# One more wait for the previous group's landing ahead of every second group of gathers

## The chip, the cores and the metric

The kernel runs on one core of one Trainium2 chip. The metric is the device time of one execution in microseconds. Engines: PE is TensorE (PEld its weight loads), DVE is VectorE, ACT is ScalarE, POOL is GpSimd, SP is SyncE; a "q" behind a name is that engine's sequencer.

## What is computed

Two graph networks, one after the other, over the same graph of 6250 nodes and 100,000 edges sorted by destination. Destinations are drawn as `6250 * u ** 2`, so low-numbered nodes have many edges and high-numbered ones few. Cut to what matters:

```
# four graph convolutions (with self loops), widths 128, 256, 256, 128
h = x @ W; msg = h[src] * dinv[src] * dinv[dst]; c = segment_sum(msg, dst) + b
h = elu(layernorm(c * sigmoid(a)))            # not after the fourth
# two attention layers, 8 heads
att = einsum(q[dst], k[src]) / scale; ex = exp(clip(att))
aggr = segment_sum(v[src] * ex, dst) / segment_sum(ex, dst)
x = x + aggr @ Wo + bo;  x = x + gelu(layernorm(x) @ W1 + b1) @ W2 + b2
```

## The kernel before

Nodes are cut into 49 tiles of 128, edges into columns of 128 edges (one a partition), and four columns make a group (`GC = 4`). Six passes `p` = 0 to 5 run over the edges: four convolutions (`CONVS = 4`) and two attention layers. In a pass, POOL gathers for each column the 128 source rows from a table in HBM into one slot of `ring`, by an indirect DMA (L1391). `ring` has 28 slots, seven groups (`RG = 7`), so that one lap is 28 gathers. The rows are 512 bytes wide in p = 0 and 3 and 1 KB in p = 1, 2, 4 and 5.

Order on POOL, in `gather_lap`: for each group `q` of the lap it waits until the group's slots are free (`groups_freed`), then issues the four gathers; each counts 16 on its own semaphore `landed[j]` when its rows have landed. Ahead of the groups with odd q there is one wait more, on `landed[q * GC - 2]`, which is the third gather of the group before. At `q == RG // 2` the index columns of the next lap are copied to `idx_stage` (L1376).

SP waits for all four `landed` of a group and passes it on as `group_landed` (L1304 in the convolutions, L1331 to L1333 in attention, where it also loads the group's destinations as `dst_row`). Consumers:

- Convolutions: PE multiplies each group with 0/1 masks and sums in PSUM (L1853); DVE builds the masks (L788) and counts the freed groups (L838, L828). The ten tiles with the most edges (five pairs) aren't gathered. They use a dense matrix read from HBM (L1835). A pass has five rounds, each of one dense pair followed by four gathered pairs; the gathered tiles are 10 to 48, and the number of groups in a round falls from 31 in the first to 14 real ones in the last. A pass gathers 448 columns, 16 laps.
- Attention: PE spreads the queries (L1777), DVE multiplies them with the gathered keys (L990, once a group), reduces and clips, ACT takes the exponential (L1502), DVE scales the values (L1005), PE sums (L1787). ACT counts the freed group after L1005 (L1506). A pass gathers 784 columns, 196 groups, 28 laps. All 49 tiles are gathered, from the one with 28 groups down to those with two or three.

At the end of a pass POOL waits until the next table is written; the next pass starts with an empty ring.

Of the kernel before, what the change touches and what calls it, by code (L numbers as in the profile page):

```python
# [55 lines left out]
def build_gnn(nc, w, out):  # L56
# [84 lines left out]
    with ExitStack() as ctx:  # L141
# [1198 lines left out]
        def _(pool):  # L1340
# [33 lines left out]
            def stage(half, col):  # L1374

                pool.tensor_copy(idx_stage[:, half, :], src_idx[:, bass.ds(col, RING)]).then_inc(idx_staged, 1)  # L1376

            def gather_lap(p, lap, half, staged, ahead_col):

                for q in range(RG):  # L1380
                    if q == 0:
                        pool.wait_ge(idx_staged, staged + 1)
                        pool.sem_inc(staging_seen, 1)

                    if q % 2 == 1:
                        pool.wait_ge(landed[q * GC - 2], lap * 16 + 16)
                        pool.sem_inc(slots_seen, 1)
                    pool.wait_ge(groups_freed, lap * RG + q + 1)
                    pool.sem_inc(slots_seen, 1)
                    for j in range(q * GC, (q + 1) * GC):  # L1390
                        pool.indirect_dma_start(  # L1391
                            ring[:, j, 0:WIDTH[p]], None, tables[p][:, :],
                            bass.IndirectOffsetOnAxis(ap=idx_stage[:, half, j:j + 1], axis=0),
                        ).then_inc(landed[j], 16)
                    if q == RG // 2:


                        pool.wait_ge(group_landed, lap * RG + 1)
                        pool.sem_inc(staging_seen, 1)
                        stage(1 - half, ahead_col)  # L1400
# [6 lines left out]
            for p in range(CONVS):  # L1407


                pool.wait_ge(rows_written, 16 * stores_before(p))  # L1410
                if p > 0:
                    pool.sem_inc(groups_freed, 2)
                    pool.wait_ge(idx_staged, p * (2 * laps + 1))
                    pool.sem_inc(staging_seen, 1)
                stage(0, lap_col(0))
                with pool.Fori(0, laps) as two:
                    for half in range(2):
                        lap = two * 2 + half
                        gather_lap(p, p * 2 * laps + lap, half, p * (2 * laps + 1) + lap, lap_col(lap + 1))
            for p in range(CONVS, PASSES):  # L1420


                pool.wait_ge(rows_written, 16 * stores_before(p))
                if p == CONVS:
                    pool.sem_inc(groups_freed, 2)
                before = CONVS * (2 * laps + 1) + (p - CONVS) * (LAPS * sweeps + 1)
                pool.wait_ge(idx_staged, before)
                pool.sem_inc(staging_seen, 1)
                stage(0, 0)
                with pool.Fori(0, sweeps) as s:  # L1430
                    with pool.Fori(0, LAPS // 2) as two:
                        for half in range(2):
                            lap = two * 2 + half
                            gather_lap(p, CONVS * 2 * laps + ((p - CONVS) * sweeps + s) * LAPS + lap, half,
                                       before + s * LAPS + lap, (lap + 1) * RING)
# [664 lines left out]
```

## Time and profile before

| | us |
|---|---|
| median of 3 runs | 6945.87 (6944.21 to 6949.85) |
| the profiled execution's own time | 6944.21 |
| its span in the profile | 6942.4 |
| PE busy | 4951.7 (71%) |
| DVE busy | 3877.4 (56%) |
| POOL busy | 3361.6 (48%) |
| mean granted TensorE clock | 0.822 |

The span runs from the first to the last instruction of the profiled execution, and a busy share is an average over passes with different limits. Windows in the rows below are microseconds from the span's start. The passes' gathers lie at 820 to 1585 (p = 0), 1623 to 2402, 2441 to 3245, 3289 to 3950, 3976 to 5345 and 5451 to 6842 (p = 5). A row of a wait view reads: engine, tile and line that stood idle, what ended the idle time, then microseconds in total, times, and the longest.

### The profile page before, as it was taken

The page shows a single profiled execution, that of the slowest core. Times are in us where ns is not written, and L with a number is a line of the kernel's source. Part 1 is how long each engine was busy: PE and PEld are TensorE (multiplying, and loading weights), DVE is VectorE, ACT ScalarE, POOL GpSimd, SP SyncE. Part 2 cuts the span into 40 slices and gives each one's busy share as a digit, 9 for nine tenths or more (in the row PEclk, how much of TensorE's full clock was granted, in tenths as well). Part 3 has the DMA queues.
Part 4 walks back from the last instruction along what each step waited for, and adds up shares of the span by engine and source line. Part 5 has one row for each costly group of instructions (what it writes and reads, how often), then busy time and mean ns, then how long its engine had stood idle before and what let it go on. Part 6 is the DMA issues. An engine that isn't in the chain of part 4 may idle for free.

```text
span 6942.4 us, 114357 instructions
## 1 busy us (share of the span) xinstructions
PE 4951.7 (71%) x25539; PEld 3756.3 (54%) x25540; DVE 3877.4 (56%) x10619; ACT 678.0 (10%) x1598; POOL 3361.6 (48%) x3512
## 2 busy tenths in 40 slices
PE   2677756777788878887577666777777666676766
PEld 1111355555666666676465544555666445565655
DVE  8644355663344423444245566677666567666665
ACT  0011100000000000000001100111122100111111
POOL 0000176554555465553666566665443366654441
PEclk9755667667999989998688788898888888888887
DMA  1011323323443343332333244443332244433331
GB/s 48 19 56 59 129 67 94 92 83 103 121 124 121 103 123 116 117 114 84 96 120 104 87 129 128 130 128 109 102 97 86 87 131 128 130 111 102 93 90 48
DMA packets 308014, 695.45 MB, mean 100 GB/s; under 512 B 68843, under 2 KB 118116, under 8 KB 306526
## 3 DMA queue, kind: packets, MB, share of 16 engines
q0 software_dynamic: 146944, 381.90, 19.7%
q10 hardware_dynamic: 94612, 196.31, 8.4%
q1 hardware_dynamic: 66250, 114.82, 5.5%
q8 instruction: 88, 1.44, 0.1%
q14 instruction: 120, 0.98, 0.0%
HBM read 624.93 MB, written 67.83 MB: 100 GB/s over the span
## 4 chain that ended last, share of the span: by engine, by line
PE 34%; DVE 20%; issue 16%; POOL 10%; DVEq 8%; DMA 8%; ACT 2%; SPq 0%; POOLq 0%; ACTq 0%
POOL ring L1391 10%; PE acc_ps L1853 8%; PE acc_ps L1835 8%; DMA ring<-rows,idx_stage 6%; PE q_ps L1777 4%; PE acc_ps L1787 3%; PE bank L1889 2%; DVE wide L990 2%; DVE dots L993 2%; DVE even_rows L582 2%; DVE masks L808 1%; PE bank L2028 1%; DVEq L710 1%; DVEq L466 1%; DVE masks L788 1%
## 5 line engine op out<-in xcount | busy, mean ns | idle before, releaser
L1391 POOL DMA_INDIRECT ring<-rows,idx_stage x3360 | 3323.9, 989 | 2290.7 <-issue 910.9
L1853 PE MATMUL acc_ps<-ring,masks 128*128 x4800 | 1140.7, 398 | 573.7 <-DVE masks L788 323.2
L1853 PEld LDWEIGHTS acc_ps<-ring,masks 128*128 128x128 f32 x4800 | 919.1, 240 | 769.3 <-issue 691.1
L1777 PE MATMUL q_ps<-odd_rows,conv_only 128*128 (+1 forms) x3904 | 728.1, 352 | 657.1 <-DVE conv_only L796 649.9
L788 DVE SCALAR_TENSOR_TENSOR masks<-dst_f,neg_first,lane 128x256 f32<-128x256 f32 x1200 | 545.0, 483 | 989.6 <-PE acc_ps L1853 819.9
L1777 PEld LDWEIGHTS q_ps<-odd_rows,conv_only 128*128 128x128 f32 x3904 | 643.4, 253 | 726.6 <-issue 722.5
L1787 PE MATMUL acc_ps<-msg,masks 128*128 x3904 | 630.7, 311 | 192.4 <-DVE msg L1005 192.3
L1787 PEld LDWEIGHTS acc_ps<-msg,masks 128*128 128x128 f32 x3904 | 576.0, 217 | 321.1 <-issue 312.7
L1376 POOL COPY idx_stage<-src_idx 128x28 int32 (+1 forms) x126 | 31.6, 251 | 1184.8 <-DVE bias_part L727 811.7
L808 DVE SCALAR_TENSOR_TENSOR masks<-dst_f,neg_first,lane 128x512 f32<-128x512 f32 x488 | 366.8, 752 | 244.4 <-PE acc_ps L1787 234.9
L796 DVE TENSOR_SCALAR conv_only<-conv_only,node_id 128x512 f32 x488 | 244.0, 500 | 371.4 <-SPq L1333 191.5
L1758 PE MATMUL q_ps<-bias_rows,zeros_bf 128*128 128x512 bf16 x1450 | 423.1, 430 | 0.0
L710 DVE TENSOR_SCALAR ring<-ring 128x784 f16 x434 | 184.1, 424 | 316.1 <-PE q_ps L1748 113.0
L1005 DVE TENSOR_TENSOR msg<-ring,msg x392 | 271.0, 691 | 72.9 <-ACT msg L1502 71.5
L993 DVE TENSOR_REDUCE dots<-wide 128x32 f32<-128x512 f32 x392 | 269.0, 686 | 13.4
L990 DVE TENSOR_TENSOR wide<-q_ps,ring 128x512 f32 x392 | 270.4, 690 | 6.8 <-PE q_ps L1777 2.0
L582 DVE TENSOR_TENSOR even_rows<-lane_bf,even_rows 128x1024 bf16<-128x1024 bf16 x196 | 242.8, 1239 | 49.2 <-PE bank L1713 39.8
L889 DVE TENSOR_SCALAR rows<-acc_ps,dinv 128x256 f32<-128x256 f32 (+1 forms) x147 | 64.1, 436 | 364.4 <-PE q_ps L1762 298.3
L1502 ACT ACTIVATE msg<-logits 128x32 f32 x392 | 89.1, 227 | 1616.3 <-DVE logits L1001 1616.3
L1758 PEld LDWEIGHTS q_ps<-bias_rows,zeros_bf 128*128 128x128 bf16 x1450 | 158.3, 109 | 138.8 <-issue 52.3
L1713 PE MATMUL bank<-even_rows 128*128 128x49 bf16 x1568 | 91.2, 210 | 191.6 <-DVE even_rows L584 191.5
L1661 ACT ACTIVATE wide<-q_ps 128x512 f32<-128x512 f32 (+2 forms) x75 | 38.9, 519 | 1831.6 <-PE q_ps L1762 1831.6
(278 smaller groups left out, 6199.0 us busy)
## 6 DMA issues: line engine op xcount, KB each, us to landing
conv_only<-dst_rows SPq DMA_DIRECT2D x394, 256.0 KB, 3.3
ring<-rows,idx_stage POOLq DMA_INDIRECT x3360, 2.8
adjacency<-odd_rows ACTq DMA_DIRECT2D x10, 3136.0 KB, 8.8
conv_only<-adjacency ACTq DMA_DIRECT2D x70, 384.0 KB, 4.4
msg<-adjacency ACTq DMA_DIRECT2D x60, 384.0 KB
wide<-adjacency ACTq DMA_DIRECT2D x60, 384.0 KB
turn_b<-adjacency ACTq DMA_DIRECT2D x60, 384.0 KB, 4.5
part<-adjacency ACTq DMA_DIRECT2D x30, 448.0 KB
```

The lines of the kernel that those rows point to most:

```text
L582: vec.tensor_tensor(one_lo[:, j0:j1, :], lane_bf[:, :].unsqueeze(1).broadcast_to([P, k, P]), lo_f[:, e, bass.ds(b * HC + j0, k)].unsqueeze ...
L788: return vec.scalar_tensor_tensor(out=to, in0=dst_f[:, bass.ds(col + 2 * h, 2)].unsqueeze(2).broadcast_to([P, 2, P]), scalar=neg_first[:, ...
L808: vec.scalar_tensor_tensor(out=masks[:, u, :, :], in0=dst_f[:, bass.ds(col, GC)].unsqueeze(2).broadcast_to([P, GC, P]), scalar=neg_first[: ...
L990: vec.tensor_tensor(qk[:, :, :], q_ps[:, k, :].rearrange("p a (c f) -> p (a c) f", f=D), ring[:, bass.ds(slot, GC), 0:D], ALU.mult).then_i ...
L993: vec.tensor_reduce(dots[:, :, :], qk[:, :, :].rearrange("p c (h d) -> p c h d", h=H), AX_X, ALU.add).then_inc(edge_step, 1)
L1005: vec.tensor_tensor(msg[:, k, :, 0:D].rearrange("p a c (h d) -> p (a c) h d", h=H), ring[:, bass.ds(slot, GC), D:KV].rearrange("p c (h d) ...
L1391: pool.indirect_dma_start(ring[:, j, 0:WIDTH[p]], None, tables[p][:, :], bass.IndirectOffsetOnAxis(ap=idx_stage[:, half, j:j + 1], axis=0) ...
L1758: pe.matmul(bank, zeros_bf[:, :], bias_rows[:, 0:512], start=True, stop=True)
L1777: ins = pe.matmul(to, mask_t[:, u, j, :], q_rows[:, bass.ds(t + u, 1), :].rearrange("p a f -> p (a f)"), start=u == 0, stop=u == nxt)
L1787: ins = pe.matmul(acc(t, 0, MSG), masks[:, u, j, :], msg[:, bass.ds(g & 1, 1), j, :].rearrange("p a m -> p (a m)"), start=False, stop=fina ...
L1835: ins = pe.matmul(to, parts(p)[q % PART_RING][:, r * P:(r + 1) * P], rows_in[p][:, k, 0:WIDTH[p]], start=False, stop=k == TILES - 1)
L1853: ins = pe.matmul(to, masks[:, u, j, :], rhs, start=False, stop=final and j == GC - 1)
```

## The change

The condition on the extra wait becomes `q > 0` in place of `q % 2 == 1`. The wait on the third gather of the group before then also stands ahead of the groups q = 2, 4 and 6, with the `sem_inc` that follows it. Ahead of q = 0 there is still none. This holds for all six passes, which share `gather_lap`.

```
@@ -1382,7 +1382,7 @@
                         pool.wait_ge(idx_staged, staged + 1)
                         pool.sem_inc(staging_seen, 1)
 
-                    if q % 2 == 1:
+                    if q > 0:
                         pool.wait_ge(landed[q * GC - 2], lap * 16 + 16)
                         pool.sem_inc(slots_seen, 1)
                     pool.wait_ge(groups_freed, lap * RG + q + 1)
```

## Rows read from the trace of the kernel before

**Rows 1.** The page of the profile, parts 1 and 4.

```profile
PE 4951.7 (71%) x25539; PEld 3756.3 (54%) x25540; DVE 3877.4 (56%) x10619; ACT 678.0 (10%) x1598; POOL 3361.6 (48%) x3512
...
POOL ring L1391 10%; PE acc_ps L1853 8%; PE acc_ps L1835 8%; DMA ring<-rows,idx_stage 6%; PE q_ps L1777 4%; PE acc_ps L1787 3%; PE bank L1889 2%; DVE wide L990 2%; DVE dots L993 2%; DVE even_rows L582 2%; DVE masks L808 1%; PE bank L2028 1%; DVEq L710 1%; DVEq L466 1%; DVE masks L788 1%
```

**Rows 2.** The page, parts 5 and 6: the gather's group and its issues.

```profile
L1391 POOL DMA_INDIRECT ring<-rows,idx_stage x3360 | 3323.9, 989 | 2290.7 <-issue 910.9
...
ring<-rows,idx_stage POOLq DMA_INDIRECT x3360, 2.8
```

**Rows 3.** Windows on L1391, p = 1, 3, 4: us, busy (count), clock, DMA share, GB/s.

```profile
1623.00:2402.00 779.00, 435.33 (x448) 0.92 0.41 124
...
3289.00:3950.00 661.00, 434.40 (x448) 0.77 0.36 106
3976.00:5345.00 1369.00, 772.24 (x784) 0.87 0.40 116
```

**Rows 4.** Timeline of POOL, early in p = 4 (start, length).

```profile
4207.60 0.94 POOL L1391 DMA_INDIRECT ring<-rows,idx_stage  x1 [0.30 <-issue]
4208.85 0.95 POOL L1391 DMA_INDIRECT ring<-rows,idx_stage  x1 [0.30 <-issue]
4212.10 0.94 POOL L1391 DMA_INDIRECT ring<-rows,idx_stage  x1 [2.30 <-DMA ring<-rows,idx_stage]
```

**Rows 5.** The chain of waits across the same gap.

```profile
4207.60 3.54 DMA ring<-rows,idx_stage
```

**Rows 6.** Window of the first 84 groups of p = 4, L1391 alone.

```profile
3976.00:4490.50 514.50, 335.18 (x336) 0.84 0.45 129
```

**Rows 7.** Windows of p = 4 before and after its 84th L990, L990 alone.

```profile
3976.00:4499.40 523.40, 57.23 (x83) 0.84 0.45 129
...
4499.40:5397.50 898.10, 77.92 (x113) 0.88 0.36 103
```

**Rows 8.** Waits of POOL late in p = 4 (us in total, times, longest).

```profile
POOL ring L1391 <- ACTq L1506: 180.8, 48, 9.4
```

**Rows 9.** Waits of POOL in the first 84 groups of p = 4.

```profile
POOL ring L1391 <- DMA ring<-rows,idx_stage: 64.4, 27, 3.5
POOL ring L1391 <- ACTq L1506: 17.6, 8, 2.9
```

**Rows 10.** Waits of POOL in the first 84 groups of p = 5.

```profile
POOL ring L1391 <- DMA ring<-rows,idx_stage: 60.2, 26, 3.2
POOL ring L1391 <- ACTq L1506: 21.6, 10, 3.5
```

**Rows 11.** Waits of POOL in p = 3.

```profile
POOL ring L1391 <- DMA ring<-rows,idx_stage: 62.9, 40, 3.8
POOL ring L1391 <- DVEq L838: 21.4, 9, 5.0
```

**Rows 12.** Waits of POOL in the first rounds of p = 0, 1, 2.

```profile
POOL ring L1391 <- DMA ring<-rows,idx_stage: 17.0, 12, 3.2
...
POOL ring L1391 <- DMA ring<-rows,idx_stage: 14.3, 9, 2.0
...
POOL ring L1391 <- DMA ring<-rows,idx_stage: 21.0, 11, 3.5
```

**Rows 13.** Waits of PE in the first and second round of p = 1.

```profile
PE acc_ps L1853 <- SPq L1304: 27.0, 10, 4.6
...
PE acc_ps L1853 <- SPq L1304: 1.3, 2, 0.7
```

**Rows 14.** Source view of L1391, early p = 4 and then p = 3: landings.

```profile
DMA to landing us min/median/max: 2.7/3.4/4.8
...
DMA to landing us min/median/max: 2.4/2.5/5.0
```

**Rows 15.** Timeline of POOL: fourth gather of the 84th group of p = 4.

```profile
4489.03 1.33 POOL L1391 DMA_INDIRECT ring<-rows,idx_stage  x1 [0.30 <-issue]
```

**Rows 16.** Timeline of DVE: the 84th L990 of p = 4.

```profile
4499.48 0.67 DVE L990 TENSOR_TENSOR wide<-q_ps,ring 128x512 f32 x1
```

More of the change, by code:

```diff
@@ L1383, in gather_lap @@
                         pool.sem_inc(staging_seen, 1)
-                    if q % 2 == 1:
+                    if q > 0:
                         pool.wait_ge(landed[q * GC - 2], lap * 16 + 16)
```

## The prediction

> **What bounds the kernel now.** I read the page first, for who is busy and what the chain holds [rows 1]. No engine is near full: PE is busy 71% of the span and POOL 48%. But the chain has 10% in the gather L1391 itself and 6% in the landing of gathers, so POOL's issuing sets the time somewhere. The group list and the issue list then give the size of that work [rows 2]: 3360 gathers, 989 ns each on average, 2.8 us to landing in the median.
>
> Next I split L1391 by pass [rows 3]. The pass with p = 1 takes 1.74 us per gather (779.0 / 448), the one with p = 3 only 1.47 (1.25 would be without any wait), and p = 4 takes 1.75 over the whole pass. The timeline of POOL in an early stretch of p = 4 shows why about 1.5 is the floor [rows 4]: gathers start every 1.25 us (0.95 of work, 0.30 to the next), and ahead of group q = 1, 3 or 5 there is a gap of about 2.2 instead of 0.30. The chain there names it [rows 5]: the third gather of the group before started at 4207.60, 3.54 us later it had landed, and POOL needs another 0.96 to start its next gather at 4212.10. That is the wait the diff touches.
>
> The windows say where this floor counts. In p = 4 the 336 gathers of the first 84 groups take 514.5 us, 6.13 a group [rows 6]; after that DVE, which starts on a group with L990, takes 898.1 / 113 = 7.95 us a group [rows 7], and POOL then waits for free slots instead, 180.8 us in 48 waits on ACT's count [rows 8]. So early p = 4 and 5 (destination tiles with many edges) are bound by the gathers, the late parts by PE and DVE. p = 3 is bound by gathers nearly throughout: its free-slot waits are 21.4 us in all [rows 11]. In p = 0 to 2 only the first round of four pairs is: PE waits 27.0 us on SP's group count there in p = 1, and 1.3 us in the second round [rows 13].
>
> **The change.** Nothing is removed. Ahead of q = 2, 4 and 6 there is now the same wait (third gather of the group before has landed), and a `sem_inc`. Per lap of seven groups that is 3 more waits, 3 x 120 laps = 360 (3360 gathers / 28). Behind the waiting instruction on POOL stand the four gathers of that group, all later ones, and once a lap the index copy L1376; SP waits for their landings, and PE and DVE for SP. SP's own loads of `dst_row` hang on `groups_freed` and move with the consumers. q = 0 stays without a wait.
>
> Price of one added wait. Where the ring is full the group before has landed long ago, so the wait is met and costs nothing but its two sequencer instructions; the free-slot wait right behind it hides them. Where gathers bind, the third gather starts 2.5 us ahead of the next group's turn and needs 3.54 to land, so the wait is not met. Its price is the gap of today's waits less 0.30. Early p = 4: (64.4 + 17.6) / 35 = 2.34, less 0.30 is 2.04 (the 8 put down to ACT have the same 2.2 us; DMA was the later in fact). Early p = 5: (60.2 + 21.6) / 36 = 2.27, less 0.30 is 1.97 [rows 9, 10]. p = 3: 62.9 / 40 = 1.57, so 1.27 [rows 11]. First rounds of p = 0, 1, 2: 17.0 / 12, 14.3 / 9 and 21.0 / 11, so 1.12, 1.29 and 1.61 [rows 12]. Bounds: the gap goes with the landing, 3.4 us in the median early in p = 4 and 2.5 in p = 3 [rows 14]; so from 0.9 (a landing of 2.5) to 2.3 a wait.
>
> The Trainium skill ("DMA: Bandwidth & Descriptors", "Anatomy of one DMA") puts a DMA from GpSimd at 2.0 us plus bytes / 436e3, an estimate of 2.3 us for 128 rows of 1 KB. By that an unmet wait would cost some 0.75, and the sum would be near 90 us instead of the one below; early p = 4 shows 3.4, so the trace is not with it there.
>
> How much reaches the end:
> - p = 4. Groups 0 to 83 hold 36 added waits (11 laps x 3, and q = 2, 4, 6 of the twelfth). The fourth gather of group 83 starts at 4489.03, so it lands about 4492.6; DVE takes the group at 4499.48, its 84th L990 [rows 15, 16]. That lead of 6.9 us is eaten first: 36 x 2.04 - 6.9 = 67. Does the bound reach further? New supply is (514.5 / 84 + 3 x 2.04 / 7) = 7.0 us a group against DVE's 7.95 afterwards, so little more is added after group 83.
> - p = 5, same shape, same lead taken: 36 x 1.97 - 6.9 = 64.
> - p = 3. 16 laps x 3 = 48 waits x 1.27 = 61. The stalls for a free slot, 21.4 us in 9, are the cover. They come right after PE's dense pairs, four of them long; less the 0.30 and the DMA waits they stand in for, I count 13 as usable: 61 - 13 = 48.
> - First rounds. p = 0: 13 waits x 1.12 = 15. p = 1: the first three are hidden by a full ring, 10 x 1.29 = 13. p = 2: 13 x 1.61 = 21, of which I take 18, since one of the 11 gaps was long. The second rounds (7 waits, about 9 us) end with a lead of some microseconds; 2 each, 6. Later rounds start with a full ring and end ahead: 0. Together 52. If that cover were gone, the rest of these passes' 144 waits would cost up to 110 x 1.2 = 130.
>
> Sum: 67 + 64 + 48 + 52 = 231. The profiled execution took 6944.2 (span 6942.4), so 7175. The median of the runs is 6945.9, 1.7 higher, which I leave out.
>
> **Rivals.**
> 1. *The landings get shorter.* Today POOL runs 8 or 12 gathers in a row; with 4 there are fewer in flight together. For it: the landing median is 3.4 us where gathers and `dst_row` loads meet and 2.5 in p = 3 [rows 14]. Against it: p = 3 issues its gathers in runs of 8 and 12 at the same pace and has a median within 0.1 of its shortest landing, so the length of the run does not make the 3.4; and the 16 DMA engines are busy 0.45 of the time [rows 7]. If each landing got x shorter, the old waits would give back 36x and the new ones cost 36(2.04 - x). At x = 0.4 a pass of attention gains 36 x 0.8 = 29 us back, and with 0.2 in the others the sum is about 231 - 58 - 30 = 143: 7087. The break-even is x = 1.02 a wait; beyond that the kernel is *faster*. At 1.3 attention gives -20 a pass, and p = 3, if it gains as much, -20 more: 6885.
> The Trainium skill speaks for this one ("DMA: Bandwidth & Descriptors", "Latency and other measured facts"): "Lighter HBM load → smaller fixed cost". The rows differ by 0.9 us between loaded and unloaded stretches, which agrees in direction; but one gather less in flight does not unload the `dst_row` transfers.
> 2. *The waits are met anyway*, because the landing of the third gather is mostly over when the group's turn comes: 6944, no change. Against it: 4207.60 + 3.54 is past 4209.8, when POOL was ready [rows 4, 5].
> 3. *The bound spreads.* If PE's granted clock falls when it idles more (0.77 in p = 3, 0.92 in p = 1 [rows 3]), or the wait costs 2.3 with all its tails, then the gathers bind past group 100, the second and third rounds of p = 0 to 2 bind too and the leads go: 2 x (42 x 2.3) + 48 x 1.8 + 100 = 380 as a ceiling: 7245 to 7324.
> 4. *Cover in p = 0 to 3 is better than I count*: only attention pays, 131 + 25: 7100. This lies at the edge of my case.
>
> **How the numbers follow.** Forecast 7175, with its own range 7110 to 7235: from 0.9 to 1.7 us a wait at the low end (1.7 in attention: 2 x 54 + 48 x 0.95 - 13 + 25 = 166), 2.3 at the high end (2 x 76 + 48 x 1.8 - 13 + 65 = 290). Chance 0.75. Rival 1: a smaller loss, 7000 to 7110, 0.09; faster, 0.04. Rival 2: 0.03. Rival 3: 0.09. The range of 7095 to 7245 takes in the near halves of rivals 1 and 3 and leaves out less than 2 in 10. Within 0.2% (14 us, about what a measurement can tell) 0.03, faster 0.04, slower 0.93.
>
> **What the changed profile would show.** Early in p = 4: gaps of about 2.2 us ahead of every group but q = 0, so a lap of 28 gathers takes about 48.5 us instead of 42.9, POOL's DMA waits there double in number at an equal mean, and landing stays at 3.4. L990 up to its 84th falls 65 to 70 us behind, and no more is lost after it. p = 3 grows from 661 to near 709. p = 1 grows by under 20, with shorter waits of POOL on L838. I am wrong if the mean gap of early p = 4 falls well below 2.2 (rival 1), if p = 1 grows by 50 (rival 3), or if the second half of p = 4 is longer too.

## The result and the profile after

The changed kernel takes 7133.61 us in the median (4 runs, 7126.53 to 7137.48), the one before 6947.86 beside it (4 runs, 6944.21 to 6952.57): ratio 1.0266, with an interval of 1.0248 to 1.0284, so some 186 us slower. Its profiled execution took 7115.46 us (span 7112.9, granted clock 0.829), whose span is 170.5 us longer than that of the profile before. The two profiles therefore hold 170 of the 186 us.

The page of the changed kernel, parts 4 and 5, beside [rows 1, 2]:

```profile
PE 32%; DVE 18%; issue 16%; DMA 14%; POOL 10%; DVEq 7%; ACT 2%; POOLq 0%; SPq 0%; ACTq 0%
DMA ring<-rows,idx_stage 12%; POOL ring L1391 10%; PE acc_ps L1853 7%; PE acc_ps L1835 7%; PE q_ps L1777 4%; PE acc_ps L1787 3%; PE bank L1889 2%; DVE wide L990 1%; DVE dots L993 1%; DVE even_rows L582 1%; DVE masks L808 1%; PE bank L2028 1%; PE acc_ps L1747 1%; DVEq L459 1%; DVEq L466 1%
...
L1391 POOL DMA_INDIRECT ring<-rows,idx_stage x3360 | 3329.0, 991 | 2482.3 <-DMA ring<-rows,idx_stage 914.5
L1853 PE MATMUL acc_ps<-ring,masks 128*128 x4800 | 1147.8, 400 | 681.9 <-SPq L1304 352.2
```

The gather itself costs what it did (991 ns, 3360 of them). What grew is the landing of gathers in the chain, from 6% to 12%. PE's idle time ahead of L1853 is now mostly for SP's group count.

By pass, from the first gather of one to the first of the next, the spans grew by 22, 27, 15, 50, 26 and 32 us for p = 0 to 5, and the stretch ahead of p = 0 fell by 2. Passes that an edit leaves alone still differ by up to 7 us from one profiled execution to the next (p = 3 took 688 us before and 680 in the first experiment below, where it is unchanged), so a difference of a few us in one pass says nothing. Windows on L1391 of p = 1, 3 and 4, to be laid beside [rows 3]:

```profile
1643.00:2447.00 804.00, 435.10 (x448) 0.93 0.40 120
3351.00:4053.00 702.00, 431.83 (x447) 0.77 0.34 100
4089.00:5481.00 1392.00, 773.15 (x784) 0.87 0.39 114
```

p = 1 takes 25 us more by these windows and p = 4 only 23. The window of p = 3 misses its last gather (447 of 448); by the timeline p = 3 takes 46 more up to its last gather, and 50 with its tail. The granted clock is the same to 0.01 in all three. The windows of the first 84 groups of p = 4 and 5, and L990 before and after its 84th of p = 4, beside [rows 6, 7]:

```profile
4089.00:4637.00 548.00, 331.78 (x336) 0.84 0.41 121
5590.00:6141.00 551.00, 334.05 (x337) 0.84 0.42 121
...
4089.00:4639.90 550.90, 57.14 (x83) 0.84 0.41 121
4639.90:5537.70 897.80, 77.82 (x113) 0.89 0.36 104
```

L990's 84th comes 550.9 us into p = 4 instead of 523.4, and the 113 after it take 897.8 against 898.1. So the loss is where the prediction put it and stops where it said, but it is 28 us (35 in p = 5) and not 67 (64). The waits of POOL in those 84 groups of p = 4, those of p = 5, and those of p = 3, beside [rows 9 to 11] (us in total, times, longest):

```profile
POOL ring L1391 <- DMA ring<-rows,idx_stage: 101.6, 60, 3.2
POOL ring L1391 <- ACTq L1506: 12.7, 7, 2.7
...
POOL ring L1391 <- DMA ring<-rows,idx_stage: 118.8, 66, 3.5
POOL ring L1391 <- ACTq L1506: 11.8, 6, 2.8
...
POOL ring L1391 <- DMA ring<-rows,idx_stage: 145.2, 90, 5.1
POOL ring L1391 <- DVEq L838: 6.7, 7, 1.3
POOL ring L1391 <- DVEq L828: 4.6, 1, 4.6
```

In p = 4 the gaps became twice as many, and by these rows their mean fell from 2.34 to 114.3 / 67 = 1.71 us; in p = 5 it fell from 2.27 to 130.6 / 72 = 1.81. The rows of p = 4 miss five gaps, which the view puts down to "issue". The timeline has all 72: 133.2 us, a mean of 1.85, against 85.4 / 37 = 2.31 before.

For p = 3, [rows 11] start at 3330 and leave out the pass's first three gaps, while the rows above cover the whole pass: 78.0 us in 43 before, 145.2 in 90 now. Over the same part of the pass it is 62.9 / 40 = 1.57 before and 127.2 / 86 = 1.48 now, and by the timeline the median gap ahead of q = 1, 3 and 5 is 1.3 in both kernels. So in p = 4 and 5 the same edit met something that p = 3 does not have. The landings of L1391, early in p = 4 and then in p = 3, beside [rows 14]:

```profile
DMA to landing us min/median/max: 2.7/3.0/4.6
...
DMA to landing us min/median/max: 2.4/2.6/5.9
```

3.4 became 3.0 in p = 4; in p = 3, from 3400 to 4050, it is 2.6 in the kernel before too. Such a median covers only the gathers whose landing the profile has. Of the first 336 of p = 4 these are 48 before (the third gathers of the groups q = 0, 2 and 4 and the fourth of q = 4) and 96 after (the third gather of every group, and the second of q = 4), so the two do not compare the same gathers; experiment 2 comes back to it.

**Two theories.** A: the long landings are collisions with SP's `dst_row` load (L1308), and which gather it hits depends on where POOL's gaps are. B: a landing is long because many gathers are in flight together, and waiting more often thins them out (the prediction's rival 1). The timelines of SP and POOL show what A is about. The kernel before, SP and then POOL (start, length):

```profile
4207.32 0.34 SPq L1308 DMA_DIRECT2D conv_only<-dst_rows  x1
...
4207.60 0.94 POOL L1391 DMA_INDIRECT ring<-rows,idx_stage  x1 [0.30 <-issue]
4208.85 0.95 POOL L1391 DMA_INDIRECT ring<-rows,idx_stage  x1 [0.30 <-issue]
4212.10 0.94 POOL L1391 DMA_INDIRECT ring<-rows,idx_stage  x1 [2.30 <-DMA ring<-rows,idx_stage]
```

The changed kernel, the same two engines:

```profile
4333.57 0.34 SPq L1308 DMA_DIRECT2D conv_only<-dst_rows  x1
4339.89 0.34 SPq L1308 DMA_DIRECT2D conv_only<-dst_rows  x1
...
4332.51 0.94 POOL L1391 DMA_INDIRECT ring<-rows,idx_stage  x1 [1.54 <-DMA ring<-rows,idx_stage]
4333.76 0.95 POOL L1391 DMA_INDIRECT ring<-rows,idx_stage  x1 [0.30 <-issue]
4335.01 0.95 POOL L1391 DMA_INDIRECT ring<-rows,idx_stage  x1 [0.30 <-issue]
4336.26 1.12 POOL L1391 DMA_INDIRECT ring<-rows,idx_stage  x1 [0.30 <-issue]
4339.06 0.95 POOL L1391 DMA_INDIRECT ring<-rows,idx_stage  x1 [1.68 <-DMA ring<-rows,idx_stage]
```

SP issues the load when the last gather of a group, and its own previous load, have landed. Before, the next group has run on without a gap by then, and the load goes out at 4207.32, just ahead of that group's third gather at 4207.60, the very one that POOL will wait for: 3.54 us to land [rows 5]. After, the next group has itself waited, so the load goes out about 1 us after its first gather (4333.57 and 4332.51; 4339.89 and 4339.06). That is 1.4 us ahead of the third gather, which starts at 4335.01 and has landed 3.10 us later by the chain of waits. The median gap in the first 84 groups of p = 4, read from the timeline, is, for q = 1 to 6: before 2.8, 0.3, 2.3, 0.16, 2.1, 0.3; after 3.1, 1.5, 1.65, 1.46, 1.55, 1.6 (the index copy ahead of q = 4 is not counted). The new gaps are 1.5, not 2.2; the old ones at q = 3 and 5 gave 0.6 each back; only q = 1, whose preceding group (q = 0) still runs on, kept its 3.

### The profile page after: what moved, and what is told of

Read it like the earlier page. It is cut to its first block, busy times and chain, and to the rows that moved or that the text cites. A ratio compares the mean times of both kernels' runs of the same rounds, so it can differ in the third digit from the quotient of the medians.

```text
span 7112.9 us, 114495 instructions
## 1 busy us (share of the span) xinstructions
PE 4951.4 (70%) x25317; PEld 3761.7 (53%) x25540; DVE 3873.3 (54%) x10619; ACT 678.4 (10%) x1598; POOL 3368.2 (47%) x3512
## 4 chain that ended last, share of the span: by engine, by line
PE 32%; DVE 18%; issue 16%; DMA 14%; POOL 10%; DVEq 7%; ACT 2%; POOLq 0%; SPq 0%; ACTq 0%
DMA ring<-rows,idx_stage 12%; POOL ring L1391 10%; PE acc_ps L1853 7%; PE acc_ps L1835 7%; PE q_ps L1777 4%; PE acc_ps L1787 3%; PE bank L1889 2%; DVE wide L990 1%; DVE dots L993 1%; DVE even_rows L582 1%; DVE masks L808 1%; PE bank L2028 1%; PE acc_ps L1747 1%; DVEq L459 1%; DVEq L466 1%
## 5 line engine op out<-in xcount | busy, mean ns | idle before, releaser
L1391 POOL DMA_INDIRECT ring<-rows,idx_stage x3360 | 3329.0, 991 | 2482.3 <-DMA ring<-rows,idx_stage 914.5
L1853 PE MATMUL acc_ps<-ring,masks 128*128 x4800 | 1147.8, 400 | 681.9 <-SPq L1304 352.2
L1853 PEld LDWEIGHTS acc_ps<-ring,masks 128*128 128x128 f32 x4800 | 921.4, 241 | 879.7 <-issue 802.8
L1758 PE MATMUL q_ps<-bias_rows,zeros_bf 128*128 128x512 bf16 x1228 | 370.6, 430 | 22.3 <-issue 13.9
L990 DVE TENSOR_TENSOR wide<-q_ps,ring 128x512 f32 x392 | 270.2, 689 | 7.3 <-PE q_ps L1777 2.0
```

The source lines that it names most:

```text
L990: vec.tensor_tensor(qk[:, :, :], q_ps[:, k, :].rearrange("p a (c f) -> p (a c) f", f=D), ring[:, bass.ds(slot, GC), 0:D], ALU.mult).then_i ...
L1391: pool.indirect_dma_start(ring[:, j, 0:WIDTH[p]], None, tables[p][:, :], bass.IndirectOffsetOnAxis(ap=idx_stage[:, half, j:j + 1], axis=0) ...
L1758: pe.matmul(bank, zeros_bf[:, :], bias_rows[:, 0:512], start=True, stop=True)
L1853: ins = pe.matmul(to, masks[:, u, j, :], rhs, start=False, stop=final and j == GC - 1)
```

## Experiments

**1. The two halves of the change.** `e1_attention_only` has the added waits in p = 4 and 5 alone, `e2_convolutions_only` in p = 0 to 3 alone.

```
-                    if q > 0:
+                    if q > 0 and (q % 2 == 1 or p >= CONVS):     # e1
+                    if q > 0 and (q % 2 == 1 or p < CONVS):      # e2
```

> The three added waits a lap only in the two attention passes (p = 4, 5); p = 0 to 3 wait as before. The profiles of before and after put 26 and 32 us of the change into p = 4 and 5. If that reading holds, this kernel is 55 to 65 us slower than before. If my prediction's price (2.0 us for each of 36 waits a pass) was right and something in the convolutions gave the time back, it is 131 us slower.

> The three added waits a lap only in the four convolutions. The profiles put 20, 27, 15 and 50 us into p = 0 to 3, so this kernel should be 105 to 125 us slower than before, and with the attention-only kernel add up to the change's 186. My prediction had 100 for this part.

Beside 6949.03 for the kernel before in the same batch, e1 took 7000.26 us (ratio 1.0077, interval 1.006 to 1.0094) and e2 7056.22 (1.0161, 1.0143 to 1.0178): 51 and 107 us. The prediction had 131 and 100. e1 is a little under the 55 to 65 expected (its interval is 42 to 65 us). So it is the price in attention that is wrong, and the two halves nearly add up (158 of the 186; in the profiles 48 and 113, 161 of 170). In e1, L990's 84th is 28 us (p = 4) and 29 us (p = 5) behind that of the kernel before.

**2. Lighter `dst_row` loads, under both kernels.** First a quarter of the bytes, to all 128 partitions, then 8 KB to 16 partitions. The attention masks and scores are then formed from rows that were not loaded in full; the engines' work is the same.

```
# e3 (on the kernel before), e4 (on the changed one): 64 KB
-                sp.dma_start(dst_row[:, bass.ds(slot, 1), :].rearrange("p a n -> p (a n)"),
-                             dst_rows[bass.ds(group * GC, GC), :].rearrange("(a c) n -> a (c n)", a=1)
-                             .broadcast_to([P, GC * P])).then_inc(dst_landed[q], 16)
+                sp.dma_start(dst_row[:, bass.ds(slot, 1), 0:P].rearrange("p a n -> p (a n)"),
+                             dst_rows[bass.ds(group * GC, 1), :].broadcast_to([P, P])).then_inc(dst_landed[q], 16)
# e7 (on the kernel before), e8 (on the changed one): 8 KB
+                sp.dma_start(dst_row[0:16, bass.ds(slot, 1), 0:P].rearrange("p a n -> p (a n)"),
+                             dst_rows[bass.ds(group * GC, 1), :].broadcast_to([16, P])).then_inc(dst_landed[q], 16)
```

> The kernel before, but SP loads one column of dst_row for a group in place of four (64 KB written for 256 KB), so three quarters of each mask come from stale numbers; counts of instructions stay. Theory A (the landing of the third gather collides with SP's dst_row load, which starts when the fourth gather of the group before has landed): the gap ahead of q = 3 and 5 early in p = 4 falls from 2.2 us to the 1.5 of p = 1, a lap from 42.9 to about 41, and the kernel gets 20 to 50 us faster. Theory B (the landing is long because POOL runs 8 or 12 gathers in a row): the gap stays at 2.0 or more.

> The changed kernel with the same small dst_row load (one column of four). Theory A: all gaps early in p = 4 are 1.5 us, the added waits cost 36 x 1.2 less the lead of 7 = 36 us an attention pass, nothing is given back, and this kernel is 106 + 72 = some 180 to 190 us slower than the kernel before with small loads; the gap ahead of q = 1 falls from 3.0 to 1.5. Theory B: the gap ahead of q = 1, which ends a run of 8, stays near 3 while the others are 1.5.

> The kernel before, with each dst_row load cut from 256 KB to 8 KB (16 partitions of 512 bytes); the attention rows it feeds are then wrong, the work of the engines is the same. Theory A (the long landings of early p = 4 are collisions with the dst_row load): gaps at q = 1, 3, 5 fall from 2.8, 2.2, 2.1 to about 1.5 each, a lap from 42.9 to about 40, the 84th L990 comes about 30 us earlier than before, the end 40 to 60 us earlier: 6885 to 6910. Theory C (it is the run of eight unwaited gathers ahead of q = 1 that makes its landing long): q = 1 stays at 2.7.

> The changed kernel with the same 8 KB loads. Theory A: gaps of 1.4 to 1.5 ahead of every group but q = 0 (q = 1 included), so the three added waits cost 1.2 each, nothing is given back by the old ones, and the 84th L990 is 36 x 1.2 - 7 = 36 us behind that of the kernel before with 8 KB loads, more than the 28 with full loads; the end about 114 + 2 x 36 = 186 later than it. Theory C: q = 1 stays at 2.7 to 3.

e3 took 6917.64 us (0.9951, 0.9934 to 0.9968) and e4 7102.64 (1.0217, 1.02 to 1.0234). The difference is the 185 expected. In e3 the median gaps of p = 4 at q = 3 and 5 fell from 2.3 and 2.1 to 1.9 and 1.75, between what A and B wanted, and q = 1 stayed at 2.7. In e4 q = 1 stayed at 2.7 and the others went to between 1.1 and 1.45, which is what was written down for B and not for A. So this pair does not bear A out and leaves B standing. The DMA view from 4100 to 4300 us shows what the lighter loads still are: the kernel before, e3, then e7 (queue: packets, MB, share; then the issues, KB each, us to landing):

```profile
q1 hardware_dynamic: 4656, 8.48, 14.1%
conv_only<-dst_rows SPq DMA_DIRECT2D x33, 256.0 KB, 3.4
ring<-rows,idx_stage POOLq DMA_INDIRECT x131, 3.5
```

```profile
q1 hardware_dynamic: 4896, 2.23, 4.5%
ring<-rows,idx_stage POOLq DMA_INDIRECT x134, 3.5
conv_only<-dst_rows SPq DMA_DIRECT2D x33, 64.0 KB, 3.0
```

```profile
q1 hardware_dynamic: 1120, 0.29, 0.6%
ring<-rows,idx_stage POOLq DMA_INDIRECT x141, 2.7
```

A quarter of the bytes still goes out in as many packets (4896 against 4656 for 33 loads). The median of the gathers is 3.5 us in both, but not over the same gathers: the profile has 18 landings of the 131 before and 29 of the 134 in e3, some of them first and second gathers. The third gathers alone, over the first 84 groups of p = 4, land in the mean after 4.0, 3.6 and 3.4 us before (groups q = 0, 2 and 4), after 3.9, 3.2 and 3.1 in e3, and after about 2.8 in all three in e7. So a quarter of the bytes in as many packets takes away a part of the collision, and e3 is 31 us faster; the 8 KB loads, with 32 packets each instead of some 145, take away nearly all of it. Since e7 cuts bytes and packets (and the partitions, 16 instead of 128) together, no run separates what the packets cost from what the bytes cost.

e7 took 6891.59 us (0.9922, 0.9905 to 0.9938) and e8 7076.03 (1.0185, 1.0168 to 1.0202), beside 6941.34. The waits of POOL in the first 84 groups of p = 4, e7 and e8:

```profile
POOL ring L1390 <- ACTq L1505: 35.2, 24, 2.0
POOL ring L1390 <- DMA ring<-rows,idx_stage: 20.6, 13, 2.4
```

```profile
POOL ring L1390 <- DMA ring<-rows,idx_stage: 73.6, 56, 2.8
POOL ring L1390 <- ACTq L1505: 19.8, 13, 2.1
```

e7: 55.8 / 37 = 1.51 us a gap, against 2.34 with full loads, and 1.50, 1.52 and 1.48 at q = 1, 3 and 5. That is theory A's number, q = 1 included. It still runs eight and twelve gathers in a row, as the kernel before does, so without the load the run's length adds nothing, and B falls as the whole cause. e8: 93.4 / 69 = 1.35. The fourth gather of POOL's 84th group starts 44.5 us (p = 4) and 41.8 us (p = 5) later in the pass than in e7, so 36 added waits cost 1.24 and 1.16 each with hardly any collision to shift. Less the leads of 10 and 14 us that are eaten, L990's 84th is 34 and 28 us behind that of e7, where 36 was expected. With full loads the added waits cost about 1.3 each by the medians, and the old ones give something back.

What A says of one gather can be read gather by gather: when it starts, when it has landed, and when SP issues the nearest load. Mean landing of the third gathers of a group, in us, with their number, over the first 84 groups of p = 4; the load is the last one issued until 1 us behind the gather's start:

| SP's load is issued | before and changed | e5, e6 | e3, e4 (64 KB) | e7 (8 KB) |
|---|---|---|---|---|
| more than 1 us ahead of the gather | 3.0 (71) | 3.1 (23) | 2.9 (59) | 2.8 (12) |
| 0 to 0.5 us ahead | 3.5 (20) | 3.4 (18) | 3.1 (19) | 2.8 (24) |
| 0.4 to 1 us behind | 4.15 (22) | 4.3 (20) | 3.9 (18) | 2.9 (9) |

Down each column the landing goes with the place of the load. Before and after agree in the last row (4.1 and 4.2), p = 5 has the values of the first column within 0.1, and e5 and e6 (experiment 6), which have more gathers in flight, within 0.2. Most gathers of the last row are those of q = 0, but four of q = 4 and 6 in e5 that meet the load at the same place take 4.5 to 5.6, so it is not a matter of the group. In the kernel before the load is mostly 0 to 0.5 us ahead of the third gather of q = 2 and 4; in the changed one it is 1 us or more ahead of nearly every third gather but that of q = 0.

It also shows why q = 1 kept its gap. The load falls 0.3 to 0.9 us behind the third gather of q = 0 in 11 of 12 laps before and in 11 of 12 after; in the twelfth it does not, and that gather lands in 2.7 in both. One such lap of the changed kernel, SP, then POOL's third gather of q = 0 and first of q = 1, and the landing of that third gather:

```profile
4366.57 0.34 SPq L1308 DMA_DIRECT2D conv_only<-dst_rows  x1
...
4366.02 0.94 POOL L1391 DMA_INDIRECT ring<-rows,idx_stage  x1 [0.30 <-issue]
4371.30 0.94 POOL L1391 DMA_INDIRECT ring<-rows,idx_stage  x1 [3.09 <-DMA ring<-rows,idx_stage]
...
DMA to landing us min/median/max: 4.3/4.3/4.3
```

**3. One added wait a lap.** A says which of the old gaps must shrink when one wait is added, so this run tests the phase alone.

```
-                    if q > 0:
+                    if q % 2 == 1 or q == 4:
```

> The kernel before with one added wait a lap, ahead of q = 4 (on the third gather of the group before), in all passes. Theory A (the dst_row load issued when group q - 2 has landed falls on the third gather ahead of a waited group only if the group before ran on without a gap): early in p = 4 the gap at q = 1 stays 2.8 and q = 3 stays 2.2, the new one at q = 4 is 1.5 to 1.7, and the old one at q = 5 falls from 2.1 to about 1.5. So attention pays 12 x (1.3 - 0.6) - 7, about nothing a pass; p = 3 pays 16 x 1.0 to 1.25 = 16 to 20, the first rounds 4 to 8 each: 6970 to 6995. Theory of the prediction (every added wait costs 2.0, old ones unchanged): attention 12 x 2.0 - 7 = 17 a pass more, and q = 5 stays at 2.1: 7005 to 7025.

6989.02 us beside 6941.66 (1.0079, 1.0061 to 1.0097). The median gaps in p = 4 are 3.06, 0.30, 2.13, 1.30, 1.50 and 0.30 for q = 1 to 6, in p = 5 2.81, 0.30, 2.26, 1.18, 1.50 and 0.30: q = 5 fell from 2.1 to 1.5 and q = 1 and 3 stayed. L990's 84th is 6 and 5 us behind, not the 17 of the prediction's price. One lap in its timeline, by the first gathers of its groups q = 4, 5, 1, 3:

```profile
4206.02 0.99 POOL L1391 DMA_INDIRECT ring<-rows,idx_stage  x1 [1.60 <-DMA ring<-rows,idx_stage]
...
4212.43 0.94 POOL L1391 DMA_INDIRECT ring<-rows,idx_stage  x1 [1.33 <-DMA ring<-rows,idx_stage]
...
4230.91 0.94 POOL L1391 DMA_INDIRECT ring<-rows,idx_stage  x1 [3.06 <-DMA ring<-rows,idx_stage]
...
4242.82 0.98 POOL L1391 DMA_INDIRECT ring<-rows,idx_stage  x1 [2.13 <-ACTq L1506]
```

Behind a group that had waited the gap is 1.3 to 1.6; behind a group that ran on it is 2.1 to 3.1. The two attention passes took 12 us more together, where the prediction's price gives 34.

**4. Is it the waiting or the wait instruction?** The added waits stay, but on a gather that has landed by then.

```
-                        pool.wait_ge(landed[q * GC - 2], lap * 16 + 16)
+                        pool.wait_ge(landed[q * GC - (2 if q % 2 else 4)], lap * 16 + 16)
```

> The three added waits a lap stay, but ahead of q = 2, 4 and 6 they wait for the first gather of the group before, which has landed by then; q = 1, 3 and 5 wait for the third as in the kernel before. Theory A (the change costs only the time in which the added waits are not met): same as the kernel before, 6944 to 6958, laps of 42.9 us early in p = 4. Theory D (the wait and the sem_inc themselves cost, by holding up POOL's sequencer 360 times): 0.1 to 0.3 us each, 6980 or more.

6949.39 us (10 runs) beside 6941.66 (12): 1.0011, interval 1.0001 to 1.002. Within 0.2%, laps as before: 360 waits and `sem_inc` that are met cost at most some 14 us together by the interval, and so the instructions themselves explain at most that much of the 186.

**5. A dearer wait.** Each wait on the fourth gather.

```
-                        pool.wait_ge(landed[q * GC - 2], lap * 16 + 16)
+                        pool.wait_ge(landed[q * GC - 1], lap * 16 + 16)
```

> The changed kernel with each wait on the fourth gather of the group before instead of the third, so every gap grows by one turn of 1.25 us. Theory A with the gathers as the bound: early in p = 4 a lap of 28 takes 45.7 + 6 x 1.25 = 53.2 us, 7.6 a group and still under the 7.95 of DVE afterwards, so 90 to 100 more a pass of attention; p = 3 some 115 more; p = 0 to 2 some 40 to 60 more each, since at about 50 us a lap the gathers bind in all rounds: 7480 to 7680. If instead the phase of the dst_row loads or the cover of PE takes most of it, below 7350.

7640.46 us beside 6941.66 (1.1016, 1.0996 to 1.1036). Against the changed kernel's profile, p = 4 and 5 grew by 94 and 83, L990's 84th of p = 4 by 74 and the four convolution passes by about 350 together; p = 0 to 2 took 66, 91 and 79 of that and not the 40 to 60 that I expected, p = 3 112. If every one of a pass's 96 waits of 1.25 reached the end, it would be 120, so at this price the gathers bind in most rounds of p = 0 to 2 and not in the first alone. This is the prediction's rival 3, which needs a dearer wait than the change had.

**6. Cheaper waits.** The same six waits a lap, each on an older gather.

```
-                        pool.wait_ge(landed[q * GC - 2], lap * 16 + 16)
+                        pool.wait_ge(landed[q * GC - 3], lap * 16 + 16)     # e5
+                        pool.wait_ge(landed[q * GC - 4], lap * 16 + 16)     # e6
```

> The changed kernel, but each group with q > 0 waits for the second gather of the group before instead of the third. Theory A (a landing lasts 2.5 us where no dst_row load meets it, however the gathers are grouped; POOL starts 0.96 us after it): the second gather has landed and POOL is free at about 3.7 us after its start, which is when the fourth gather's turn is over anyway, so gaps fall to 0.3 to 0.5 us and only q = 1 keeps some 1.7. A lap of 28 gathers takes about 37 us against 42.9 before and 45.7 after. Faster than both: 6830 to 6930, depending on how early PE and DVE become the bound in p = 4 and 5. Theory B (one more gather in flight lengthens every landing, which is what a wait on the third gather keeps away): landings of 3.4 and more, gaps above 1, 6950 or more.

> As the one before, but waiting for the first gather of the group before. Theory A: the wait is always met, all gaps 0.3, and by the time it equals the kernel that waits for the second gather within 10 us (faster by at most the q = 1 gaps, 24 of 1.4 us). Theory B: with more in flight the landings grow and it is slower than the one that waits for the second gather.

e5 took 6815.53 us beside 6941.34 (0.9816, 0.9799 to 0.9832), e6 6763.48 (0.9744, 0.9728 to 0.9761). Both beat both kernels, and e5 is faster than the 6830 to 6930 expected. In the profiles of e5 and e6, POOL's gathers and what ended the idle time before them, from 4100 to 4400 us:

```profile
L1391 POOL DMA_INDIRECT ring<-rows,idx_stage x215 | 215.2, 1001 | 84.4 <-issue 67.2 <-DMA ring<-rows,idx_stage 9.5 <-ACTq L1506 7.1
```

```profile
L1391 POOL DMA_INDIRECT ring<-rows,idx_stage x216 | 218.0, 1009 | 75.4 <-issue 63.0 <-ACTq L1506 10.2 <-DMA ring<-rows,idx_stage 1.8
```

The landing costs POOL 9.5 and 1.8 us in these 300; in the changed kernel it is 56.6. Over the first 84 groups of p = 4, the gaps over 0.6 us add up to 34.4 and 3.0 us, against 133.2. With more gathers in flight the landings are hardly longer where the load falls at the same place: 3.1, 3.4 and 4.3 us against 3.0, 3.5 and 4.15 (the table in experiment 2). That is the second blow to theory B. e6 came out 52 us faster than e5 where I had expected 10 at most: at q = 5 and 6 of p = 4, e5 still has median gaps of 0.93 and 0.83, and over p = 4 and 5 it gains 31 and 34 us where e6 gains 53 and 43.

## Why the prediction came out as it did

The forecast of 7175 lay 41 us above the 7134 measured, inside its range (which it gives as 7110 to 7235 and once as 7095 to 7245). The direction, the places of the loss and where it stops were right. The total is right only roughly, and partly by luck: attention's 131 was 58 in the profile, less than half, the convolutions' 100 were 114, and the profiled execution of the changed kernel lies 18 us under the median of its runs.

- *POOL's gathers bind early p = 4 and 5, p = 3 and the first rounds*: right. The second half of p = 4 lost nothing (897.8 against 898.1), and the fast kernels of experiment 6 gain in all six passes.
- *Price of an added wait in p = 4 and 5, 2.04 and 1.97 us*: wrong, and it is the step that failed. The fourth gather of POOL's 84th group starts 34.5 us later in the pass in p = 4 and 40.5 in p = 5, so 36 added waits cost 0.96 and 1.12 each net. In p = 4 the medians split this: the new gaps are 1.2 to 1.3 above the 0.3 or 0.16 before them (3.8 a lap), and the old ones give 0.9 a lap back, 12 x 2.9 = 35. In p = 5 the gaps ahead of q = 2, 4 and 6 add up to 48 us more and those ahead of q = 1, 3 and 5 to 8 less. The prediction took today's gap as a property of the wait. Part of it was a collision with the `dst_row` load, whose place the added wait itself moved.
- *The lead of 6.9 us is eaten first*: right. L990's 84th now comes 4.2 us after the last gather of its group starts, against 10.5, so 6.3 were eaten (5.2 in p = 5). The pass term is 34.5 - 6.3 = 28 instead of 67, and 40.5 - 5.2 = 35 instead of 64; at the end of the passes, 26 and 32.
- *p = 3, 48 us*: it grew by 50 (by 46 in e2). SP loads no `dst_row` there, and the gap kept its size (median 1.3 before and after), so its price carried over. The parts of the term are less good than its sum: the gaps ahead of q = 2, 4 and 6 grew by 51 us where the prediction had 61 less 13, and the old ones gave 5 back.
- *p = 0 to 2, 52 us*: 64. p = 0 22 instead of 17, p = 1 27 instead of 15, p = 2 15 instead of 20. In e2, with the same edit in these passes, they grew by 17, 32 and 18, so only the miss in p = 1 is clear. In p = 1 the first round came as foreseen and the second did not. PE's waits on SP's group count there, first and second round, beside [rows 13]:

```profile
PE acc_ps L1853 <- SPq L1304: 40.1, 12, 4.6
...
PE acc_ps L1853 <- SPq L1304: 12.5, 5, 3.2
```

  The first has 13 us more, as in the sum. The second has 11 more where the sum had 2: its lead "of some microseconds" was less than the 7 waits took.
- *Rival 1* had the form that happened: old waits give back, new ones cost less. Its sum, 36(2.04 - x) - 36x, gives the 34.5 of p = 4 at x = 0.54. The prediction set it aside because runs of 8 and 12 gathers in p = 3 land quickly. That argument was sound, as experiment 2 shows; but it excluded one cause of shorter landings, not the others. The prediction even had the right suspect: it said that the 3.4 is where gathers and `dst_row` loads meet, and that these loads move with the consumers. It did not ask where a load would fall once the gaps moved. The quoted sentence of the Trainium skill ("DMA: Bandwidth & Descriptors", "Latency and other measured facts"), lighter load and smaller fixed cost, agrees with experiment 2 in direction: with a quarter of the bytes in the loads the third gathers of q = 2 and 4 land 0.3 to 0.4 us sooner.
- *What the changed profile would show*: the doubled number of waits at an equal mean, and a lap of 48.5 us, were wrong (1.85 instead of 2.31; 548 / 12 = 45.7 us; 42.9 + 3 x 2.04 would have been 49.0). The condition written down for "I am wrong", a mean gap well below 2.2 early in p = 4, is the one that was met.

The Trainium skill ("DMA: Bandwidth & Descriptors", "Queues, rings and completion order") says that a DMA engine with work from several queue rows takes turns between them packet by packet. Experiment 2 fits this but does not prove it: at an equal number of packets and a quarter of the bytes most of the longest landings stay (3.9 us after 4.0 at q = 0, 3.2 after 3.6 at q = 2), and with 32 packets and 8 KB the landing is 2.8. It does not by itself give the 0.5 to 1.1 us that a collision costs.

Open is how much of a collision is packets and how much bytes, and why SP's load comes out behind the third gather of q = 0 and ahead of those of q = 2 and 4. The 15 us between the medians' difference and the spans' are not explained either. The profiled execution of the changed kernel is 11 us under the fastest of its four runs, and its granted clock was 0.829 where theirs was 0.816 to 0.818; no run tests whether the one made the other.

## What to carry to other kernels

The cost of a wait on a transfer is what is left of its landing when the engine gets there, and the restart behind it (0.96 us on POOL here, against 0.30 without a wait). So wait on an older transfer before you add or drop waits: the same six waits a lap made this kernel 2.7% slower on the third gather of the group before, and 2.6% faster than the original on the first. When you price a new wait by the gaps of existing ones, ask first whether the gap is longer than in a stretch without other traffic; if it is, look up in the timeline when the other queue issues, and work out where that falls once the waits have moved. If two stretches of one trace have different landings (here 3.4 and 2.5 us), price the added wait by the shorter one unless you can show that the collision will repeat. And before you compare two medians of landings, look which gathers they are taken over.

## What the runs showed of the hardware that was not expected

What a 256 KB load on SP's queue costs a gather on POOL's depends on when it is issued: the gather lands in 3.0 us if the load went out more than 1 us ahead of it, in 3.5 if it went out 0 to 0.5 us ahead, and in 4.15 if it came 0.4 to 1 us behind. A load of a quarter of the bytes in as many packets still costs most of that at the worst place (3.9), one of 8 KB in 32 packets next to nothing (2.8 to 2.9).

Keeping more gathers in flight costs little: waiting on the first instead of the third gather of the group before leaves the landings within 0.2 us at the same place of the load, and the kernel takes 370 us less than the changed one.
